# A softmax's division moved from the probabilities to the output, in the first self attention of a two-layer decoder

## The chip, the cores and the metric

The kernel is one program on the 8 cores of one Trainium2 chip. In the first attention each core works on 16 pairs of a head and a batch with all 256 tokens; core c then carries the 256 rows of batch c // 2 on and writes one half of them, 128 rows, at the end. The cores don't talk to each other. The metric is the device time in microseconds of the slowest core. A core has five engines with queues of their own, each worked off in order: TensorE (PE, with weight loads as PEld), VectorE (DVE), ScalarE (ACT), GpSimd (POOL) and SyncE (SP, which only issues DMAs here). They wait for each other through semaphores.

## The reference, cut to what matters

Two decoder layers, each of self attention, cross attention and a mixture of experts, each followed by a residual sum and a layer norm. The change touches the first self attention alone:

```python
scores = jnp.einsum('bhqd,bhkd->bhqk', Q, K) / jnp.sqrt(jnp.float32(hd))
...
scores = scores + jax.nn.sigmoid(et_gate) * tp + is_gate
attn = jax.nn.softmax(scores, axis=-1)
context = jnp.matmul(attn, V)
context = context.transpose(0, 2, 1, 3, 4).reshape(Bb, Tt, D)
return context @ Wo.T + bo
...
x = _layernorm(x + _L0_attn_ref(x, ...), axis=-1)
```

There are 16 heads of 8 dimensions, 256 tokens and 4 batches. The reference's transpose acts on the scores of five axes as the broadcast time bias leaves them, so that heads and batches change places in the output; a core therefore works on 16 pairs of a head and a batch. In this text such a pair is called a head, 0 to 15.

## The kernel before, in words

**Order.** `ORDER` is a list of steps, each a name with a kind (`a0` is the first self attention) and a number. Every engine has a table `part` of functions and walks the same list, taking the steps that it knows. So the list sets the order in every queue. For `a0` it is made by `attention` up to the scores of head 8, and then written out by hand in `MIDDLE`, where the end of the first attention is woven together with the start of the cross attention (`x0`).

**A head of a0.** GpSimd (the first three: VectorE) masks the queries for it, `mask`. TensorE makes the scores, 128 x 256 for each of two tiles of queries, into one PSUM bank of three, `scores`. VectorE adds the bias, keeps the negated scores in `PR` and takes their row minimum in the same instruction, `exps` on VectorE (L1041). ScalarE takes the exponential in place with a row sum by its accumulator, `exps` on ScalarE (L772). VectorE takes the sums' reciprocals (L1065) and scales the probabilities in place (L1067), `finish`. TensorE transposes them in four pieces into one PSUM bank of two, `turn` (L515), and ScalarE copies that to `PT` (L756).

**Four heads.** When four heads are copied, TensorE multiplies them with the values, `values` (L436): 32 products (4 residues of the tokens x 2 tiles of keys x 4 heads), whose weights are 32 columns wide and zero but for 8 of them, so that head j's output lands in the partitions 32j to 32j + 31 and residue r's in 8 of those. An fp32 product shows as two records, hence 64 records a group. ScalarE copies the 64 columns to `a0_heads`. After two groups `a0_out` multiplies with the output matrix, and VectorE adds the residual (`add`, L1114) and takes the layer norm (`var`, `normed`), once for each of the two tiles of rows.

**What stands beside it.** `x0_turn` transposes the first tile of normed rows, `x0_query` and `x0_scores` begin the cross attention with it. `BUSY` puts products whose results nobody reads ahead of some steps, two ahead of `x0_turn 0` and two ahead of `x0_query 0`. Bank 5 alone takes the output of `values` (`OUTS`), banks 3 and 4 the turns (`TURNS`), 0 to 2 the scores (`SCORES`). `banks.take` waits until a bank's last reader is through.

The chip's other stages, `f0`, `d1`, `x1` and `f1`, follow and aren't touched.

Of the kernel before, what the change touches and what calls it, by code (L numbers as in the profile page):

```python
# [75 lines left out]
def attention(kind, items, mask_ahead):  # L76


    rounds = []
    for i in range(-1, items + 3):  # L80
        r = []
        if 0 <= i + mask_ahead < items and i + mask_ahead >= FIRST_MASKS:
            r.append(("mask", kind, i + mask_ahead))
        if i + 1 < items:
            r.append(("scores", kind, i + 1))
        if 0 <= i < items:
            r.append(("exps", kind, i))
        if 0 <= i - 1 < items:
            r.append(("finish", kind, i - 1))
        if 0 <= i - 2 < items:  # L90
            r.append(("turn", kind, i - 2))
        if i >= 3 and (i - 3) % G4 == G4 - 1:
            r.append(("values", kind, (i - 3) // G4))
        if r:
            rounds.append(r)
    return rounds
# [7 lines left out]


MIDDLE = """
scores a0 9, exps a0 8, scores a0 10, turn a0 6, finish a0 7, mask a0 12, exps a0 9, finish a0 8, turn a0 7,
mask a0 13, scores a0 11, finish a0 9, turn a0 8, exps a0 10, scores a0 12, values a0 1, mask a0 14, exps a0 11,
turn a0 9, finish a0 10, exps a0 12, mask a0 15, a0_out 0, scores a0 13, finish a0 11, add a0 0, turn a0 10,
scores a0 14, var a0 0, exps a0 13, finish a0 12, turn a0 11, scores a0 15, finish a0 13, exps a0 14, exps a0 15,  # L110
turn a0 12, normed a0 0, values a0 2, x0_turn 0, turn a0 13, finish a0 14, finish a0 15, x0_turned 0, turn a0 14,
turn a0 15, values a0 3, x0_query 0, a0_out 1, x0_queried 0, add a0 1, x0_scores 0 0, var a0 1, x0_biased 0 0,
normed a0 1, x0_scores 0 1, x0_turn 1, x0_less 0 0, x0_turned 1, x0_biased 0 1, x0_query 1, x0_exp 0 0, x0_queried 1,
x0_less 0 1, x0_probs 0 0, x0_scores 1 0, x0_biased 1 0, x0_placed 0 0, x0_exp 0 1, x0_scores 1 1, x0_less 1 0,
# [143 lines left out]
def decoder(nc, I, out):  # L258
    with ExitStack() as ctx:
        def sb(name, shape, dt=F32):  # L260
            return ctx.enter_context(nc.sbuf_tensor(name, shape, dt))
# [37 lines left out]
        sums = sb("sums", [P, H, QT, 2])  # L299
        recip = sb("recip", [P, H, QT, 2])  # L300
        a0_vals = sb("a0_vals", [P, QT, H, 2 * PADV + HD])
        a0_heads = sb("a0_heads", [P, QT, US, 2, AS])
        bias_neg = sb("bias_neg", [P, QT, T])
        gates = sb("gates_", [P, 4])
# [65 lines left out]
        masked = sem("masked")  # L370
        least_new = sem("least_new")
        exp_new = sem("exp_new")
        probs_new = sem("probs_new")
        masked_p = sem("masked_p")
        joined_new = sem("joined_new")
        recip_new = sem("recip_new")
# [57 lines left out]
        def _(pe):  # L434
# [65 lines left out]
            def turn(kind, s):  # L500
                if kind == "a0":
                    pe.wait_ge(arrived["second"], N_IN)
                    pe.wait_ge(probs_new, s + 1)
                elif kind == "d1":
                    pe.wait_ge(joined_new, s + 1)
                else:
                    banks.await_read(pe, ("a", kind, s))
                i = banks.take(pe, ("t", kind, s), TURNS)
                if kind == "x1":
                    for kb in range(X1B):  # L510
                        last = pe.transpose(PS[:, i, kb * P:(kb + 1) * P], PR[:, s % RING, kb * P:(kb + 1) * P], ident)  # L511
                else:
                    for kt in range(QT):
                        for qt in range(QT):
                            last = pe.transpose(PS[:, i, kt * T + qt * P:kt * T + (qt + 1) * P],  # L515
                                                probs(kind, s, qt)[:, kt * P:(kt + 1) * P], ident)
                last.then_inc(banks.full[i], 1)

            def values(kind, g):
# [12 lines left out]
                if kind == "a0":  # L532

                    n = US * AS
                    for r in range(RS):
                        for kt in range(QT):
                            for j in range(G4):
                                s = G4 * g + j
                                last = mm(PS[STRIP * j:STRIP * (j + 1), i, 0:n],
                                          a0_vals[:, kt, s, PADV - HD * r:PADV - HD * r + STRIP],  # L540
                                          PT[:, s % RING, kt * T + r * n:kt * T + (r + 1) * n],
                                          r == 0 and kt == 0, r == RS - 1 and kt == QT - 1)
                elif kind == "d1":
                    for kt in range(QT):
                        for j in range(G4):
                            s = G4 * g + j
                            last = mm(PS[STRIP * j:STRIP * (j + 1), i, 0:T], d1_vals[:, kt, s, :],
                                      PT[:, s % RING, kt * T:(kt + 1) * T], kt == 0, kt == QT - 1)
                else:
                    for kb in range(X1B):  # L550
                        for j in range(G4):
                            s = G4 * g + j
                            last = mm(PS[STRIP * j:STRIP * (j + 1), i, 0:P], x1_vals[:, kb, s, :],
                                      PT[:, s % RING, kb * P:(kb + 1) * P], kb == 0, kb == X1B - 1)
# [198 lines left out]
        def _(act):  # L753
# [13 lines left out]
            def exps(kind, s):  # L767
                if kind == "a0":

                    banks.await_read(act, ("a", kind, s))  # L770
                    for qt in range(QT):
                        last = act.activation(probs(kind, s, qt), probs(kind, s, qt), ACT.Exp, scale=-1.0,  # L772
                                              bias=least[:, s, qt, 0:1], accum_out=sums[:, s, qt, 0:1])
                    last.then_inc(exp_new, 1)
                elif kind == "d1":
                    if 2 * s >= RING:
# [26 lines left out]

            def values(kind, g):
                if kind == "a0":
                    copy_out(("o", kind, g), a0_heads[:, g // 2, :, g % 2, :],
                             lambda i: PS[:, i, 0:US * AS].rearrange("p (u a) -> p u a", a=AS))
                elif kind == "d1":
                    if g >= 2:
                        banks.await_read(act, ("o", kind, g - 2))  # L810
                    copy_out(("r", g), d1_rT[:, g % 2, :], lambda i: PS[:, i, 0:T])
# [71 lines left out]
        def _(pool):  # L883
# [8 lines left out]
            pool.memset(neghalf[:, :], -0.5)  # L892
            pool.memset(shift[:, :], TOP)
            pool.memset(a0_vals[:, :, :, :], 0.0)
            pool.memset(x0_vb[:, :, :, :], 0.0).then_inc(zeroed, 1)
            pool.memset(d1_vals[:, :, :, :], 0.0).then_inc(zeroed, 1)
            pool.memset(x1_vals[:, :, :, :], 1.0).then_inc(zeroed, 1)
# [71 lines left out]
        def _(dve):  # L969
# [90 lines left out]
                                             accum_out=least[:, s, 0, 0:1]).then_inc(least_new, 1)  # L1060

            def finish(kind, s):
                if kind == "a0":
                    dve.wait_ge(exp_new, s + 1)
                    link(dve.reciprocal(recip[:, s, :, 0], sums[:, s, :, 0]))  # L1065
                    for qt in range(QT):
                        last = dve.tensor_scalar(probs(kind, s, qt), probs(kind, s, qt), recip[:, s, qt, 0:1], None,  # L1067
                                                 ALU.mult)
                    last.then_inc(probs_new, 1)
                elif kind == "d1":  # L1070
                    if s == H - 1:
                        for part in range(2):
                            weight_of_second(s, part)
# [22 lines left out]
                dve.tensor_copy(PT[:, s % RING, 0:w], PS[:, i, 0:w]).then_inc(banks.free[i], 1)  # L1096

            def values(kind, g):
                if kind == "d1":
                    banks.await_read(dve, ("r", g))  # L1100
                    i = banks.await_full(dve, ("o", kind, g))
# [336 lines left out]
```

## Time and profile before

| what | us |
|---|---|
| median of 3 runs (lowest to highest) | 204.73 (204.34 to 205.49) |
| the profiled execution's own time | 205.11 |
| its span on the slowest core, 1, from the first to the last instruction | 203.3 |
| spans of the 8 cores | 199.6 to 203.3 |

The profiled execution is one of the program's, and its times carry over to the others up to the scatter of the first line. The span is shorter than the time by what lies around the instructions. In the rows below a stretch is given in microseconds from the core's first instruction. Ends of matrix products are modelled, so a product's price is best read from the distance between starts. The granted clock is TensorE's, where 1.00 is 2.4 GHz and 0.50 is 1.2 GHz.

### The profile page before, as it was taken

Reading aid. Unit: us, or ns where it says so; the run is one execution under the profiler, and the core shown is the slowest. Engines: PE = TensorE matmul, PEld = TensorE weight load, DVE = VectorE, ACT = ScalarE, POOL = GpSimd, SP = SyncE. Lnnn points to the kernel's source line nnn. Section 1 sums busy time; section 2 is a strip of 40 time slices with the busy share of each in tenths; the row PEclk is TensorE's granted clock in tenths of the full one; section 3 lists DMA queues with packets and bytes.
Section 4 is the critical chain, followed back from the end, with each engine's and each line's share of the span. In section 5 each row is a group of like instructions: output and inputs, shape, how many; then the busy total and the mean of one; then the engine's idle time right before and its main releaser. Section 6 shows DMA issues by size and latency. Waiting matters only on the chain.

```text
span 203.3 us, 4214 instructions; the slowest of 8 cores (199.6 to 203.3 us)
## 1 busy us (share of the span) xinstructions
PE 170.9 (84%) x1460; PEld 139.3 (69%) x1460; DVE 133.7 (66%) x460; ACT 103.8 (51%) x317; POOL 57.0 (28%) x78
## 2 busy tenths in 40 slices
PE   0599989969799897998998998995788988689991
PEld 0279867757479896997866766773585666467881
DVE  0367998850876267654899897996165966443744
ACT  2146778780145921413798789797202555514220
POOL 8076393100201002016999980000012000011001
PEclk9999999996999999999999999999799999999999
DMA  5999980000000000000000000000000000000000
GB/s 146 275 314 322 347 308 10 0 3 3 0 0 5 0 0 0 3 0 2 3 0 3 0 0 3 0 0 2 3 0 0 2 3 0 0 3 0 0 3 15
DMA packets 1029, 9.04 MB, mean 44 GB/s; under 512 B 112, under 2 KB 240, under 8 KB 496
## 3 DMA queue, kind: packets, MB, share of 16 engines
q1 hardware_dynamic: 1008, 8.77, 13.4%
q8 instruction: 12, 0.20, 0.4%
q14 instruction: 9, 0.07, 0.1%
HBM read 8.70 MB, written 0.07 MB: 43 GB/s over the span
## 4 chain that ended last, share of the span: by engine, by line
PE 37%; DVE 28%; issue 17%; ACT 13%; DMA 3%; POOL 2%; POOLq 0%; DVEq 0%; ACTq 0%
PE PS L436 29%; DVE least L1049 6%; DVE PR L1077 5%; ACT PR L782 5%; PE PS L515 3%; DMA of_first<-in_first 3%; ACT PT L756 3%; PE PS L511 2%; ACT PR L772 2%; DVE PR L1041 1%; DVE acc L1230 1%; DVE QB L1179 1%; PE PS L449 1%; DVE x_mx L1182 1%; DVE d_c L1032 1%
## 5 line engine op out<-in xcount | busy, mean ns | idle before, releaser
L436 PE MATMUL PS<-k_all,QB 128*128 128x256 f32 x192 | 50.7, 409 | 3.1 <-ACT PR L782 2.0
L436 PEld LDWEIGHTS PS<-k_all,QB 128*128 128x128 f32 x192 | 35.7, 201 | 13.3 <-ACT PR L782 6.2
L782 ACT ACTIVATE PR<-PS,least 128x256 f32<-128x256 f32 x64 | 29.5, 474 | 9.5 <-DVE least L1049 9.3
L931 POOL TENSOR_TENSOR rstd<-ve,neghalf 128x1 f32<-128x1 f32 x9 | 5.0, 552 | 93.2 <-DVE ve L1121 93.2
L925 POOL TENSOR_SCALAR QB<-q_neg,of_first 128x256 f32<-128x256 f32 x30 | 27.4, 930 | 1.7 <-DVEq L1254 1.7
L756 ACT COPY PT<-PS 128x512 f32<-128x512 f32 (+1 forms) x40 | 22.4, 561 | 5.1 <-PE PS L515 3.5
L515 PE MATMUL PS<-of_second,PR 128*128 128x128 f32 x128 | 19.9, 280 | 4.6 <-DVE PR L1077 2.3
L1049 DVE TENSOR_REDUCE least<-PS 128x2 f32<-128x512 f32 x32 | 21.4, 670 | 1.6 <-PE PS L436 1.6
L436 PE MATMUL PS<-of_second 128*128 128x128 f32 x160 | 21.2, 282 | 1.1 <-DVEq L1181 1.1
L515 PEld LDWEIGHTS PS<-of_second,PR 128*128 128x128 f32 x128 | 15.6, 143 | 9.1 <-issue 4.3
L436 PEld LDWEIGHTS PS<-of_second 128*128 128x128 f32 x160 | 19.5, 196 | 2.4 <-DVEq L1181 2.1
L772 ACT ACTIVATE PR<-PR,least 128x256 f32<-128x256 f32 x32 | 16.0, 500 | 9.8 <-DVE least L1041 9.6
L1077 DVE SCALAR_TENSOR_TENSOR PR<-PR,d_c 128x256 f32<-128x256 f32 x32 | 16.0, 541 | 0.6
L1067 DVE TENSOR_SCALAR PR<-PR,recip 128x256 f32<-128x256 f32 x32 | 13.3, 457 | 0.6
L1041 DVE CUSTOM_DVE_ANT_0 PR<-PS,bias_neg 128x256 f32<-128x256 f32 x32 | 12.0, 417 | 1.6 <-PE PS L436 1.6
L782 ACT ACTIVATION_READ_ACCUMULATOR PR<-PS,least 128x1 f32 x64 | 13.0, 204 | 0.0
L919 POOL TENSOR_SCALAR QB<-q_neg,of_first 128x256 f32<-128x256 f32 x13 | 11.9, 933 | 0.0
L436 PE MATMUL PS<-x_keys,QB 128*128 128x319 f32 x32 | 11.4, 449 | 0.3 <-DVE QB L1021 0.3
L793 ACT ACTIVATE PR<-PS,least 128x319 f32<-128x319 f32 x16 | 8.5, 532 | 6.0 <-DVE least L1057 5.9
L935 POOL TENSOR_TENSOR rstd<-ve,neghalf 128x2 f32<-128x2 f32 x2 | 1.4, 710 | 30.3 <-DVE ve L1137 30.3
L436 PE MATMUL PS<-of_first 128*32 128x256 f32 (+1 forms) x32 | 3.8, 453 | 6.9 <-DMA of_first<-in_first 6.9
L436 PE MATMUL PS<-fT,of_sixth 128*128 128x128 f32 x72 | 9.3, 276 | 0.0
(191 smaller groups left out, 283.1 us busy)
## 6 DMA issues: line engine op xcount, KB each, us to landing
of_sixth<-in_sixth SPq DMA_DIRECT2D x1, 3456.0 KB, 28.6
of_fourth<-in_fourth SPq DMA_DIRECT2D x1, 2056.0 KB, 16.2
of_fifth<-in_fifth SPq DMA_DIRECT2D x1, 1057.0 KB, 19.5
of_third<-in_third SPq DMA_DIRECT2D x1, 1025.0 KB, 9.7
of_first<-in_first SPq DMA_DIRECT2D x1, 586.0 KB, 6.1
of_second<-in_second SPq DMA_DIRECT2D x1, 320.0 KB, 6.7
out<-X SPq DMA_DIRECT2D x1, 64.0 KB, 1.6
```

Source lines behind the costliest of these rows:

```text
L436: return pe.matmul(o, l, r, start=start, stop=stop, skip_group_check=True)
L515: last = pe.transpose(PS[:, i, kt * T + qt * P:kt * T + (qt + 1) * P], probs(kind, s, qt)[:, kt * P:(kt + 1) * P], ident)
L756: act.copy(dst, src(i)).then_inc(banks.free[i], 1)
L772: last = act.activation(probs(kind, s, qt), probs(kind, s, qt), ACT.Exp, scale=-1.0, bias=least[:, s, qt, 0:1], accum_out=sums[:, s, qt, 0:1])
L782: last = act.activation(PR[:, (2 * s + qt) % RING, j * T:(j + 1) * T], PS[:, i, j * T:(j + 1) * T], ACT.Exp, scale=-1.0, bias=least[:, s, ...
L793: act.activation(PR[:, s % RING, 0:X1K], PS[:, i, 0:X1K], ACT.Exp, scale=-1.0, bias=least[:, s, 0, 0:1]).then_inc(banks.free[i], 1)
L919: pool.tensor_scalar(QB[:, s, :], q_neg[:, 0, :], mask[:, m:m + 1], None, ALU.mult).then_inc(masked_p, 1)
L925: last = pool.tensor_scalar(QB[:, 2 * s + j, :], q_neg[:, s // (H // 2), :], mask[:, (2 * s + j) % H:(2 * s + j) % H + 1], None, ALU.mult)
L1041: last = dve.tensor_tensor_reduce(out=probs(kind, s, qt), in0=PS[:, i, qt * T:(qt + 1) * T], in1=bias_neg[:, qt, :], scale=1.0, scalar=HIG ...
L1049: dve.tensor_reduce(least[:, s, qt, :], PS[:, i, :].rearrange("p (j t) -> p j t", j=2), AX.X, ALU.min).then_inc(least_new, 1)
L1067: last = dve.tensor_scalar(probs(kind, s, qt), probs(kind, s, qt), recip[:, s, qt, 0:1], None, ALU.mult)
L1077: last = dve.scalar_tensor_tensor(out=p1, in0=p2, scalar=d1_c[:, s, qt:qt + 1], in1=p1, op0=ALU.mult, op1=ALU.add)
```

## The change

The probabilities of `a0` stay as ScalarE leaves them, without a division and without a row sum. `finish` is gone for `a0`, with its 16 entries in the order, and `turn` waits for ScalarE's exponentials instead of VectorE's scaling. `values` makes two sets of 32 products into the same bank: first one with ones in the places of the values, into columns 64 to 127, which gives each output element's row sum in the same partition and 64 columns further; then the old one into columns 0 to 63. VectorE takes the reciprocal of the sums into `a0_r` and multiplies the output with it into `a0_heads`; ScalarE's copy of it is gone. GpSimd fills `a0_ones` at the start. The order of the steps that remain is what it was.

```diff
-        if 0 <= i - 1 < items:
+        if 0 <= i - 1 < items and kind == "d1":
             r.append(("finish", kind, i - 1))
...
-scores a0 9, exps a0 8, scores a0 10, turn a0 6, finish a0 7, mask a0 12, exps a0 9, finish a0 8, turn a0 7,
-mask a0 13, scores a0 11, finish a0 9, turn a0 8, exps a0 10, scores a0 12, values a0 1, mask a0 14, exps a0 11,
-turn a0 9, finish a0 10, exps a0 12, mask a0 15, a0_out 0, scores a0 13, finish a0 11, add a0 0, turn a0 10,
-scores a0 14, var a0 0, exps a0 13, finish a0 12, turn a0 11, scores a0 15, finish a0 13, exps a0 14, exps a0 15,
-turn a0 12, normed a0 0, values a0 2, x0_turn 0, turn a0 13, finish a0 14, finish a0 15, x0_turned 0, turn a0 14,
+scores a0 9, exps a0 8, scores a0 10, turn a0 6, mask a0 12, exps a0 9, turn a0 7,
+mask a0 13, scores a0 11, turn a0 8, exps a0 10, scores a0 12, values a0 1, mask a0 14, exps a0 11,
+turn a0 9, exps a0 12, mask a0 15, a0_out 0, scores a0 13, add a0 0, turn a0 10,
+scores a0 14, var a0 0, exps a0 13, turn a0 11, scores a0 15, exps a0 14, exps a0 15,
+turn a0 12, normed a0 0, values a0 2, x0_turn 0, turn a0 13, x0_turned 0, turn a0 14,
 turn a0 15, values a0 3, x0_query 0, a0_out 1, x0_queried 0, add a0 1, x0_scores 0 0, var a0 1, x0_biased 0 0,
...
+        a0_ones = sb("a0_ones", [P, 2 * PADV + HD])
+        a0_r = sb("a0_r", [P, 2, US * AS])
...
                     pe.wait_ge(arrived["second"], N_IN)
-                    pe.wait_ge(probs_new, s + 1)
+                    pe.wait_ge(exp_new, s + 1)
...
                     n = US * AS
-                    for r in range(RS):
-                        for kt in range(QT):
-                            for j in range(G4):
-                                s = G4 * g + j
-                                last = mm(PS[STRIP * j:STRIP * (j + 1), i, 0:n],
-                                          a0_vals[:, kt, s, PADV - HD * r:PADV - HD * r + STRIP],
-                                          PT[:, s % RING, kt * T + r * n:kt * T + (r + 1) * n],
-                                          r == 0 and kt == 0, r == RS - 1 and kt == QT - 1)
+                    for o, w in ((n, None), (0, a0_vals)):
+                        for r in range(RS):
+                            rows = slice(PADV - HD * r, PADV - HD * r + STRIP)
+                            for kt in range(QT):
+                                for j in range(G4):
+                                    s = G4 * g + j
+                                    last = mm(PS[STRIP * j:STRIP * (j + 1), i, o:o + n],
+                                              a0_ones[:, rows] if w is None else w[:, kt, s, rows],
+                                              PT[:, s % RING, kt * T + r * n:kt * T + (r + 1) * n],
+                                              r == 0 and kt == 0, r == RS - 1 and kt == QT - 1)
...
                         last = act.activation(probs(kind, s, qt), probs(kind, s, qt), ACT.Exp, scale=-1.0,
-                                              bias=least[:, s, qt, 0:1], accum_out=sums[:, s, qt, 0:1])
+                                              bias=least[:, s, qt, 0:1])
...
                 if kind == "a0":
-                    copy_out(("o", kind, g), a0_heads[:, g // 2, :, g % 2, :],
-                             lambda i: PS[:, i, 0:US * AS].rearrange("p (u a) -> p u a", a=AS))
-                elif kind == "d1":
+                    return
+                if kind == "d1":
...
+            pool.memset(a0_ones[:, 0:PADV], 0.0)
+            pool.memset(a0_ones[:, PADV + HD:2 * PADV + HD], 0.0)
+            pool.memset(a0_ones[:, PADV:PADV + HD], 1.0)
...
-                if kind == "a0":
-                    dve.wait_ge(exp_new, s + 1)
-                    link(dve.reciprocal(recip[:, s, :, 0], sums[:, s, :, 0]))
-                    for qt in range(QT):
-                        last = dve.tensor_scalar(probs(kind, s, qt), probs(kind, s, qt), recip[:, s, qt, 0:1], None,
-                                                 ALU.mult)
-                    last.then_inc(probs_new, 1)
-                elif kind == "d1":
+                if kind == "d1":
...
             def values(kind, g):
+                if kind == "a0":
+                    n = US * AS
+                    i = banks.await_full(dve, ("o", kind, g))
+                    link(dve.reciprocal(a0_r[:, g % 2, :], PS[:, i, n:2 * n]))
+                    dve.tensor_tensor(a0_heads[:, g // 2, :, g % 2, :], PS[:, i, 0:n].rearrange("p (u a) -> p u a", a=AS),
+                                      a0_r[:, g % 2, :].rearrange("p (u a) -> p u a", a=AS),
+                                      ALU.mult).then_inc(banks.free[i], 1)
```

## Rows read from the trace of the kernel before

**Rows 1.** The page: busy time, share of the span and instructions of each engine.
```profile
PE 170.9 (84%) x1460; PEld 139.3 (69%) x1460; DVE 133.7 (66%) x460; ACT 103.8 (51%) x317; POOL 57.0 (28%) x78
```
**Rows 2.** Core 1 by stretch: length; PE, PEld, DVE, ACT, POOL busy (instructions); clock; DMA.
```profile
24.10:34.90 10.80, 9.48 (x168) 7.46 (x168) 10.09 (x41) 8.47 (x28) 7.98 (x8) 1.00 0.53 191
34.90:42.80 7.90, 7.58 (x130) 6.32 (x129) 6.83 (x34) 6.01 (x22) 0.98 (x2) 1.00 0.01 2
42.80:46.20 3.40, 1.32 (x9) 0.86 (x9) 1.16 (x5) 2.84 (x8) 0.00 (x0) 1.00 0.00 0
46.20:49.60 3.40, 3.40 (x70) 3.05 (x70) 0.00 (x0) 0.21 (x1) 0.00 (x0) 0.50 0.02 5
```
**Rows 3.** Core 1's timeline of TensorE: start, length, line, operation, count, idle before.
```profile
23.45 0.60 PE L515 MATMUL PS<-of_second,PR 128*128 128x128 f32 x4
...
38.21 0.60 PE L515 MATMUL PS<-of_second,PR 128*128 128x128 f32 x4
38.65 1.03 PE L436 MATMUL PS<-k_all,QB 128*128 128x256 f32 x4
39.51 0.60 PE L515 MATMUL PS<-of_second,PR 128*128 128x128 f32 x4
40.43 1.10 PE L436 MATMUL PS<-PT,a_vals 128*32 128x64 f32 x64 [0.32 <-ACT PT L756]
41.46 0.71 PE L436 MATMUL PS<-of_second 128*128 128x128 f32 x4
...
42.30 0.60 PE L515 MATMUL PS<-of_second,PR 128*128 128x128 f32 x4
```
**Rows 4.** Core 1 by line, 9.3 to 52: count, busy us, mean ns of one, idle before.
```profile
L772 ACT ACTIVATE PR<-PR,least 128x256 f32<-128x256 f32 x32 | 16.0, 500 | 9.8 <-DVE least L1041 9.6
...
L1067 DVE TENSOR_SCALAR PR<-PR,recip 128x256 f32<-128x256 f32 x32 | 13.3, 457 | 0.6
L1041 DVE CUSTOM_DVE_ANT_0 PR<-PS,bias_neg 128x256 f32<-128x256 f32 x32 | 12.0, 417 | 1.6 <-PE PS L436 1.6
...
L772 ACT ACTIVATION_READ_ACCUMULATOR PR<-PR,least 128x1 f32 x32 | 6.0, 187 | 0.0
L436 PE MATMUL PS<-PT,a_vals 128*32 128x64 f32 x256 | 5.2, 244 | 1.5 <-ACT PT L756 1.4
...
L1065 DVE RECIPROCAL recip<-sums 128x2 f32<-128x2 f32 x16 | 2.6, 160 | 1.3 <-ACT PR L772 1.2
```
**Rows 5.** Core 1's timeline, end of the stage.
```profile
43.72 0.58 ACT L756 COPY PT<-PS 128x512 f32<-128x512 f32 x1
43.86 1.22 PE L515 MATMUL PS<-of_second,PR 128*128 128x128 f32 x8 [0.96 <-ACT PT L756]
...
46.20 1.93 PE L436 MATMUL PS<-PT,a_vals 128*32 128x64 f32 x64 [1.12 <-ACT PT L756]
...
50.79 0.29 DVE L1114 TENSOR_TENSOR y<-PS,XB 128x128 f32<-128x128 f32 x1 [0.68 <-PE PS L436]
```
**Rows 6.** Core 0's timeline, end of the stage.
```profile
44.41 1.10 PE L436 MATMUL PS<-PT,a_vals 128*32 128x64 f32 x64 [1.04 <-ACT PT L756]
...
46.30 1.08 PE L436 MATMUL PS<-of_third,a_heads 32*32 32x128 f32 x32
...
47.45 0.29 DVE L1114 TENSOR_TENSOR y<-PS,XB 128x128 f32<-128x128 f32 x1 [0.68 <-PE PS L436]
```
**Rows 7.** Core 7, the last stretch of Rows 2, same columns.
```profile
46.20:49.60 3.40, 2.64 (x98) 2.46 (x102) 0.35 (x1) 0.61 (x2) 0.00 (x0) 1.00 0.02 5
```
**Rows 8.** Span and mean granted clock of two cores.
```profile
core 1: 203.3 us, clock 0.983
...
core 7: 202.3 us, clock 0.983
```
**Rows 9.** The whole run by line: a reciprocal and a sum of 64 columns, both from PSUM.
```profile
L1194 DVE RECIPROCAL x_rs<-PS 128x16 f32<-128x16 f32 x2 | 0.5, 252 | 0.4 <-PE PS L436 0.4
L1163 DVE TENSOR_TENSOR x_vb<-PS,of_third 64x64 f32<-64x64 f32 x2 | 0.4, 218 | 0.0
```

More of the change, by code:

```diff
@@ L372, in decoder @@
         exp_new = sem("exp_new")
-        probs_new = sem("probs_new")
         masked_p = sem("masked_p")
```

## The prediction, made before the changed kernel was run

> **What bounds the kernel now.** The page's table of engines comes first [rows 1]: TensorE is busy 84% of the span and VectorE 66%, but that is a mean over six layers, so the next view is busy time by stretch, in the first self attention alone [rows 2]. The reader should watch how the bound passes on. From 24.10 to 34.90 us VectorE is busy 10.09 of 10.8 us and TensorE 9.48; from 42.80 to 46.20 TensorE has 1.32 of 3.4, VectorE 1.16 and ScalarE 2.84; from 46.20 to 49.60 TensorE is busy throughout, at a granted clock of 0.50, and the others stand. So VectorE sets the pace in the middle, ScalarE the last four turns, TensorE the end. TensorE's timeline [rows 3] gives prices by differences of starts, since ends are modelled: a turn is 0.44 (38.21 to 38.65), the scores of a head 0.87 (38.65 to 39.51), the values of four heads 1.03 (40.43 to 41.46), filler and turn of X 0.84 (41.46 to 42.30, of which 0.72 is work). The list by line [rows 4] prices the rest.
>
> The end of the stage is the add after the second output product: VectorE's next work, `x0_biased`, stands behind it in its queue, and what that reads, `x0_scores`, stands behind the output product in TensorE's. On core 1 the add starts at 50.79, 4.59 after the last values at 46.20 [rows 5]. On core 0 the same stretch takes 3.04 (44.41 to 47.45) [rows 6]. The difference of 1.55 is the clock: core 1's granted clock of 0.50 is 1.2 GHz, half of full, and came after TensorE had done 1.32 us of work in 3.4 [rows 2]. The same view shows the fall on cores 1, 3 and 4 and on no other. The slowest core sets the time: 203.3 us on core 1 [rows 8]. Core 7 had full clock in that stretch [rows 7] and took 202.3 all the same; with a mean clock of 0.983 [rows 8] its slow stretch lies elsewhere.
>
> **The change, part by part.** *VectorE* loses 32 scalings of 457 ns, 13.3 us, and 16 reciprocals, 2.6 us [rows 4]. In the middle a head costs it two `exps` steps (0.42 each), a reciprocal and two scalings, 1.9 us; afterwards 0.8. It stops being the bound. *ScalarE* loses 32 accumulator reads (187 ns each in the records, 6.0 us) [rows 4] and four copies; an exp without the read is not in this stage, so I bound the gain by nothing and 0.19, and it counts for nothing either way, since ScalarE will wait for TensorE. *GpSimd* gets three memsets; it stands idle in the load phase, so nothing. No DMA is added or moved, and SP's queue is untouched.
>
> *TensorE* gains four sets of 64 records of the shape that is there 256 times [rows 4]. The price of a second set behind the first: at least 0.87, since a 256-column record takes 0.217 (0.87 for four) and 64 columns a quarter of that, in four strips side by side (64 x 0.054 / 4); at most the 1.10 that the group's busy time shows. I take 1.03, the first set's own pitch.
>
> *The divide* (reciprocal of 64 columns in PSUM, then a product) replaces a ScalarE copy of 0.21. The reciprocal isn't in the trace at this width. Below, it costs no less than 0.25, the one on 16 columns of PSUM [rows 9]; above, 160 ns for 2 columns and 252 for 16 [rows 4, 9] make 6.6 ns a column, so 0.57 for 64. I take 0.45, nearer the upper, as the slope is the only hint of a width. The product is 0.22, as the 64-column one out of PSUM [rows 9]. With 0.12 from the last record to VectorE's start and 0.1 for links, heads are ready 0.9 after the values end.
>
> The Trainium skill (VectorE: DVE Perf Modes, "First, the fixed hardware budget") says that reciprocal is an iterative divide with a repeat count of 8; at its 0.96 GHz my estimate by that page is 8.3 ns a column, 0.65 for 64, and the last add 0.2 later than in the sum below. The slope of 6.6 ns in rows 9 and 4 lies close to that; no row shows 64 columns.
>
> Now the queue. TensorE's queue is fixed in order, so I walk it from the end of turn 4, 23.45 + 4 x 0.11 = 23.89 [rows 3], to turn 13, which starts at 42.30 now. In between stand scores 8 to 15 (8 x 0.87 = 6.93), turns 5 to 12 (8 x 0.44 = 3.50), three values groups at 2.06 (6.18), one output product (1.0), filler and turn of X (0.72), some 0.3 for changes of shape, and a wait of 0.4 before that output product, as the divide takes 0.9 and only a turn of 0.49 stands in front of it: 19.0. Turn 13 then starts at 42.9, 0.6 later than now. TensorE has become the bound: three added sets (3.1 us) and the 0.4 fill all of its idle time of 1.6 and more up to there [rows 2], plus the gaps that modelled ends hide.
>
> What makes up for it lies behind. Turn 13 is now copied only at 43.72, since ScalarE is held by exps 15 (fed by VectorE late), one more copy and the values copy; with VectorE fast, scores 15 are done at 39.7 by the walk, VectorE's step adds 0.9 and ScalarE's two exps (0.5 each [rows 4]) end by 41.6, so ScalarE is free and the copy starts 0.6 after the turn does, at 43.5. From that copy to the last values takes 2.48 now (43.72 to 46.20) [rows 5], through three more copies and their waits, unchanged. The last values start at 46.0: 0.2 earlier than now.
>
> Does the new wait on VectorE cost? By the walk values 1 end at 34.2. Their divide stands in VectorE's queue ahead of exps 11, and VectorE idles until then; heads at 35.1, exps 11 on VectorE 0.8 and on ScalarE 1.0 more, 36.9. Turn 11, which needs it, comes up at 38.4: 1.5 us of cover. Divide 0 (values 0 end at 26.0) holds VectorE's exps 7 to 27.7; scores 10, which needs that bank, is due at 28.2. Divide 2 holds nobody. If the cover were gone, each microsecond beyond it would be paid in full.
>
> Tail: the second set of group 3, +1.03. The divide is ready 0.9 behind it, and TensorE has filler and a query product of 0.86 there now (values 44.41 + 1.03, output product 46.30) [rows 6]: +0.1. So at the add: -0.17 + 1.03 + 0.1 = +0.96 at equal clock.
>
> The clock decides the sign. TensorE's gaps before the last values now are 1.1 and 1.3 us on core 1; afterwards turns 13 and 14 adjoin and one gap of 1.2 to 1.4 remains. I expect no fall on cores 1, 3 and 4: -1.55 there, -0.6 net. Core 7, without that fall, pays +0.96. Slowest core: 203.2 if a core stands like 7 (-0.1), 202.7 if none does (-0.6). Middle: -0.35.
>
> The profiled execution took 205.11 us, 1.8 beyond its span, and lies 0.38 above the median of 204.73. Forecast: 205.11 - 0.35 = 204.76 on its scale, **204.4 us** as a median; this case's own range 203.7 to 205.1.
>
> **Rivals.** *The clock falls again on a late core.* For it: the last gap stays, and cores differ in when they fall. Against: the larger gaps ahead of it close. Price: -0.17, the second set between 1.03 and 2.06 (half clock); as the slow stretch was 3.4 us long on core 1 the rest runs at full clock, and I take 1.15: +1.0, 205.7.
>
> *Slower: TensorE's idle time is not VectorE's.* If the turns wait for ScalarE's copies and for the two turn banks, the gaps stay and the sets come on top: values 3 starts 3.1 late, the tail adds 1.1, the clock falls as before: +4.2 in full, 208.9; with half of the gaps staying +2.1, 206.8. For it: before turn 14 TensorE waits for a copy now [rows 5]. Against: VectorE is 93% busy (10.09 of 10.8) where the gaps start [rows 2]. It decides once TensorE idles more than 1.5 us between 24 and 43.
>
> *Faster: the second set costs 0.87.* Three sets bring the last values 0.48 forward, the tail 0.16, and no core stands like core 7: -0.6 - 0.64 = -1.25, 203.5. Against: one group's pitch is 1.03 in the record, strips and all.
>
> **How the numbers follow.** Forecast 0.50, clock again 0.20, idle not VectorE's 0.18, cheap sets 0.12. 0.5%, about what a measurement of this kernel can tell, is 1.0 us: 203.7 to 205.8. Faster: 0.10 from the cheap sets, 0.12 from the forecast's low edge (all three medians spread over 1.1 us): 0.22. Slower: 0.17 from the third, 0.09 from the clock, 0.02 from the forecast: 0.28. Same: 0.50. The range, 203.3 to 206.9, leaves out most of the slower rival and little of the faster.
>
> **What would show it.** Turn 13 at 42.9 on core 1 and values 3 at 46.0 (less any shift of the first load) show the queue right; 128 records per group in 2.06 show the set; an output product within 0.1 of the query product's end shows the divide hidden; clock 1.00 on all cores behind values 3 shows the clock. VectorE should be under 8 us busy in 24 to 35. I am wrong if turn 13 is past 44 (bound missed), or if the fall stays on the slowest core (sign missed).

## The result, and the profile after

The changed kernel takes 214.41 us (median of 4 runs, 213.56 to 215.80); the kernel before, run beside it, 205.11 (204.34 to 205.62). The ratio is 1.0458, with a 95% interval of 1.0372 to 1.0544: slower by 9.3 us, far outside the forecast's range (203.3 to 206.9) and past its slower rival (208.9). The profiled execution took 215.8. A ratio is taken against runs of the kernel before that were made beside, without the runs in which the cores of one die ran slower, so it need not be the quotient of two medians given here.

The engines of the changed kernel, from its page; the columns are those of [rows 1], then the queue that carries instructions (packets, MB, share), then the group of products that [rows 4] showed with 1.5 us of idle time in front:

```profile
PE 175.8 (82%) x1716; PEld 144.0 (67%) x1716; DVE 122.8 (57%) x420; ACT 100.2 (47%) x281; POOL 56.9 (27%) x81
...
q8 instruction: 14, 0.23, 0.4%
...
L437 PE MATMUL PS<-PT,a_vals 128*32 128x64 f32 x256 | 5.0, 220 | 7.6 <-issue 7.6
```

VectorE lost 10.9 us of work and ScalarE 3.6, the way that was planned, and TensorE got 256 records of products (128 products of two records each) with as many weight loads. Then come two things that no step of the forecast held. The values' group has 7.6 us of idle time, put down to "issue", which is time in which the engine waited for nothing that the profile shows. And the instruction queue carried 14 packets, where the same line of the page of before has 12:

```profile
q8 instruction: 12, 0.20, 0.4%
```

Spans and mean granted clock of three cores of the changed kernel; core 1 and 7 were at 203.3 and 202.3 [rows 8]:

```profile
core 1: 213.7 us, clock 0.966
...
core 3: 214.0 us, clock 0.966
...
core 7: 212.4 us, clock 0.974
```

Every core is late: the 8 spans run from 208.8 to 214.0. TensorE's timeline on core 3, the slowest, with the columns of [rows 3], shows where, first in group 0, then in group 3:

```profile
23.30 0.60 PE L516 MATMUL PS<-of_second,PR 128*128 128x128 f32 x4
23.83 1.10 PE L437 MATMUL PS<-PT,a_ones 128*32 128x64 f32 x64
24.74 1.06 PE L437 MATMUL PS<-PT,a_vals 128*32 128x64 f32 x61
31.66 0.42 PE L437 MATMUL PS<-PT,a_vals 128*32 128x64 f32 x3 [5.85 <-issue]
32.01 2.08 PE L437 MATMUL PS<-k_all,QB 128*128 128x256 f32 x4
...
53.94 1.10 PE L437 MATMUL PS<-PT,a_ones 128*32 128x64 f32 x64 [1.04 <-ACT PT L759]
54.83 1.09 PE L437 MATMUL PS<-PT,a_vals 128*32 128x64 f32 x61
57.62 0.30 PE L437 MATMUL PS<-PT,a_vals 128*32 128x64 f32 x3 [1.70 <-issue]
```

A set of 64 equal records, with all its operands there, breaks off after the 61st, for 5.85 us in group 0 and 1.70 in group 3. All eight cores break off at these two places. Numbered from 0 in the order of their starts, with matrix products, weight loads and the waits on semaphores in TensorE's queue together, TensorE's records break off before no. 443 and before no. 1467: 1024 apart. From one record's start to the next the first stop is 3.9 (core 0) to 6.7 us (core 5), the second 1.65 to 1.92.

What ends the first? DMA queues of core 3 in two stretches (23 to 29.2, then 29.2 to 30.3): kind, packets, MB, share of the 16 engines.

```profile
q1 hardware_dynamic: 73, 2.02, 101.2%
...
q1 hardware_dynamic: 14, 0.25, 56.9%
q8 instruction: 1, 0.02, 5.1%
```

Up to 29.2 the bulk loads fill all 16 DMA engines, and no packet of instructions moves. Then one does, of 16 KB; it lands at 30.2, and TensorE goes on 1.45 us later. Core 3 by stretch, columns of [rows 2], shows what the stop leaves behind:

```profile
24.00:25.70 1.70, 1.70 (x125) 1.65 (x118) 0.22 (x2) 1.40 (x3) 1.70 (x2) 1.00 0.86 244
25.70:31.60 5.90, 0.11 (x7) 0.00 (x0) 0.00 (x0) 0.00 (x0) 5.90 (x7) 0.75 0.75 261
31.60:35.00 3.40, 3.34 (x12) 2.71 (x12) 2.17 (x9) 0.93 (x3) 0.10 (x1) 0.50 0.00 0
35.00:38.50 3.50, 3.50 (x20) 3.06 (x20) 1.78 (x10) 2.37 (x6) 0.00 (x0) 0.92 0.02 7
```

In the stop no product runs, VectorE stands too, and afterwards TensorE works at a granted clock of 0.50 (1.2 GHz) to 35.

### The profile page after: what moved, and what is told of

Read it like the earlier page. It is cut to its first block, busy times and chain, and to the rows that moved or that the text cites. A ratio compares the mean times of both kernels' runs of the same rounds, so it can differ in the third digit from the quotient of the medians.

```text
span 214.0 us, 4653 instructions; the slowest of 8 cores (208.8 to 214.0 us)
## 1 busy us (share of the span) xinstructions
PE 175.8 (82%) x1716; PEld 144.0 (67%) x1716; DVE 122.8 (57%) x420; ACT 100.2 (47%) x281; POOL 56.9 (27%) x81
## 4 chain that ended last, share of the span: by engine, by line
PE 42%; DVE 24%; issue 18%; ACT 10%; DMA 3%; POOL 1%; POOLq 0%; DVEq 0%; ACTq 0%
PE PS L437 34%; DVE least L1054 6%; DVE PR L1075 5%; ACT PR L785 5%; PE PS L516 4%; DMA of_first<-in_first 3%; ACT PT L759 2%; PE PS L512 2%; DVE acc L1235 1%; DVE QB L1184 1%; PE PS L450 1%; DVE x_mx L1187 1%; DVE d_c L1037 1%; DVE PT L1094 1%; DVE X L1130 1%
## 5 line engine op out<-in xcount | busy, mean ns | idle before, releaser
L437 PE MATMUL PS<-k_all,QB 128*128 128x256 f32 x192 | 51.9, 416 | 3.1 <-ACT PR L785 2.0
L437 PEld LDWEIGHTS PS<-k_all,QB 128*128 128x128 f32 x192 | 36.3, 204 | 13.8 <-ACT PR L785 6.2
L775 ACT ACTIVATE PR<-PR,least 128x256 f32<-128x256 f32 x32 | 14.6, 503 | 19.0 <-DVE least L1046 19.0
L437 PE MATMUL PS<-of_second 128*128 128x128 f32 x160 | 20.6, 278 | 1.1 <-DVEq L1186 1.1
L437 PEld LDWEIGHTS PS<-of_second 128*128 128x128 f32 x160 | 19.0, 192 | 2.2 <-DVEq L1186 2.0
L516 PEld LDWEIGHTS PS<-of_second,PR 128*128 128x128 f32 x128 | 16.2, 146 | 6.4 <-DVE PR L1075 2.6
L1100 DVE RECIPROCAL a_r<-PS 128x64 f32<-128x64 f32 x4 | 2.2, 558 | 20.1 <-PE PS L437 20.1
L437 PE MATMUL PS<-PT,a_vals 128*32 128x64 f32 x256 | 5.0, 220 | 7.6 <-issue 7.6
L437 PEld LDWEIGHTS PS<-PT,a_vals 128*32 128x32 f32 x256 | 4.2, 110 | 7.9 <-issue 7.9
```

Of the source, the lines that this page charges most:

```text
L437: return pe.matmul(o, l, r, start=start, stop=stop, skip_group_check=True)
```

## Experiments

Theory 1: TensorE's instructions come in blocks of 256 (16 KB), the next one being fetched when the one before it is entered. The added products use up a block before the next has landed: in group 0 because the bulk loads delay the packet, in group 3 because 256 instructions are over faster than a block comes. Rival 1: the second set itself stops TensorE. Rival 2: the divide on VectorE, or the clock, is the loss.

**The block edge moved by 128 instructions** (`a_shift`), with unread products at the start, where TensorE waits for the first load:

```diff
             def a0_project():
+                pe.wait_ge(zeroed, 1)
+                for _ in range(32):
+                    mm(PS[0:STRIP, REST[0], 0:HD], a0_vals[:, 0, 0, 0:STRIP], a0_vals[:, 0, 0, 0:HD])
                 pe.wait_ge(arrived["first"], N_IN)
```

> The changed kernel with 32 unread products of zeros (128 TensorE instructions) put in front of its first projection, where TensorE waits for the first load anyway. Theory 1, instruction supply: the blocks of 256 TensorE instructions begin 128 instructions earlier in the kernel's own work. The block that came late in group 0 is asked for at the time of own record 59 instead of 187 (core 3: 14.3 instead of 23.5) and is needed at own record 315 (24.7), so the stop of 3.9 to 6.7 us in the values set of group 0 goes, and the one of 1.7 to 1.9 us in group 3 too, since its block is asked for during the work before group 3. Time 204 to 207, against 214.4. Rival 1, the second set itself stops TensorE (its bank, its accumulation, what it waits for): the stop stays at the 61st product of the values set of groups 0 and 3, time 213 to 216. Rival 2, the divide on VectorE or the lower clock costs the time: the stops are a consequence, and the time stays above 211.

Measured: 205.33 us, ratio to before 0.9998 (0.9959 to 1.0038). Work added at the start takes 9 us away. Core 3 in group 0, and then core 1 at the end of the stage:

```profile
25.98 1.10 PE L437 MATMUL PS<-PT,a_ones 128*32 128x64 f32 x64
26.90 1.08 PE L437 MATMUL PS<-PT,a_vals 128*32 128x64 f32 x64
27.91 1.13 PE L437 MATMUL PS<-k_all,QB 128*128 128x256 f32 x4
...
46.79 1.10 PE L437 MATMUL PS<-PT,a_ones 128*32 128x64 f32 x64 [1.04 <-ACT PT L762]
47.68 1.10 PE L437 MATMUL PS<-PT,a_vals 128*32 128x64 f32 x64
48.72 0.71 PE L437 MATMUL PS<-of_second 128*128 128x128 f32 x4
49.26 0.39 PE L437 MATMUL PS<-x_xT,of_third 128*128 128x128 f32 x2
49.92 1.07 PE L437 MATMUL PS<-of_third,a_heads 32*32 32x128 f32 x32 [0.27 <-DVE a_heads L1104]
```

The values sets run through, 64 of 64, in group 0 and group 3 alike, on all cores. Cores 2 and 7 keep a smaller stop, of 0.69 us from start to start, inside the first output product; it too lies at the edge of a block, before record 955 (443 + 2 x 256). Core 2:

```profile
33.27 0.63 PE L437 MATMUL PS<-of_third,a_heads 32*32 32x128 f32 x14 [0.53 <-DVE a_heads L1104]
34.33 0.84 PE L437 MATMUL PS<-of_third,a_heads 32*32 32x128 f32 x18 [0.42 <-issue]
```

The second set, the divide and the order of the work are all still there, so neither rival holds as the cause of the 9 us. On core 3 record 187, where the block ahead of no. 443 begins, is reached at 12.7 instead of 23.5, and the packet of the next block starts at 22.36 and has landed 3.3 us before record 443 is reached.

**The same on the kernel before** (`b_shift`).

> The kernel before with the 32 unread products of zeros in front of its first projection, as a control for the shifted kernel. Theory 1: no stop by the instruction blocks was seen in the kernel before, so nothing to win: 204 to 206. If the products themselves help (a higher clock at the start) or harm, this run is off by as much, and the shifted kernel has to be compared with it. Rivals 1 and 2 expect 204 to 206 as well.

Measured: 205.24 us, ratio 0.9984 (0.9938 to 1.0029). The products help nothing where there is no stop to remove. They bring a small one: core 7 waits 0.38 us at record 443, cores 1 and 6 wait 0.1.

**The edge moved by 32 instructions** (`a_shift8`: `range(8)` in place of `range(32)`).

> The changed kernel with 8 unread products of zeros in front (32 TensorE instructions instead of 128). Theory 1: the block edge falls on own record 411 instead of 443, so the stop in group 0 moves from the 61st to the 29th product of the values set; its block is asked for at own record 155 instead of 187, 2.4 us earlier on core 3 (21.1 for 23.5), so the stop is about 2 us shorter (2 to 4.5 us). In group 3 the edge before is crossed at own record 1179 instead of 1211, 3.5 us earlier (core 0: 47.6 for 51.1), so the stop there goes wholly. Time 208 to 211. Rival 1, the second set itself: the stop stays after the 61st product, both times, and the time at 213 to 216.

Measured: 215.87 us (two runs), ratio 1.0523 (1.0466 to 1.0581). Core 3, three places:

```profile
24.34 0.84 PE L437 MATMUL PS<-PT,a_vals 128*32 128x64 f32 x45
29.67 0.85 PE L437 MATMUL PS<-PT,a_vals 128*32 128x64 f32 x19 [4.48 <-issue]
...
48.81 0.38 PE L437 MATMUL PS<-of_second 128*128 128x128 f32 x1
50.13 0.49 PE L437 MATMUL PS<-of_second 128*128 128x128 f32 x3 [0.94 <-issue]
...
54.55 0.87 PE L437 MATMUL PS<-PT,a_vals 128*32 128x64 f32 x45
57.26 0.53 PE L437 MATMUL PS<-PT,a_vals 128*32 128x64 f32 x19 [1.84 <-issue]
```

The stop has moved from after 61 records to after 45: 16 records of products and their 16 weight loads, just the 32 instructions put in front. It still lies before record 443 of the list, and the later ones before 1211 (443 + 3 x 256) and 1467 (443 + 4 x 256). That is theory 1 at its sharpest; rival 1 would have kept 61. (The expectation had taken 32 off 61 and said the 29th; of 32 instructions only 16 are records of products.) But the time missed, at 216 instead of 208 to 211, in two ways. The first stop is not 2 us shorter: 1.6 to 6.2 us over the cores, since the packet waited up to 7.9 us behind the loads (core 0: entered at 20.20, packet at 28.14). And the block of record 1467 was no longer the only one to come late: the edge at 1211 now falls right behind group 2's two sets, which used up a block in 2.0 us on core 3 (1.21 to 1.87 us of stop over the cores). So the stop in group 3 did not go either. I had looked only one edge back.

**The second set alone** (`b_ones`): the kernel before, with sums, division and copies as they were, and the second set unread.

```diff
-                    for r in range(RS):
...
+                    for o, w in ((n, None), (0, a0_vals)):
+                        for r in range(RS):
...
+                                    last = mm(PS[STRIP * j:STRIP * (j + 1), i, o:o + n],
+                                              a0_ones[:, rows] if w is None else w[:, kt, s, rows],
```

> The kernel before with the second set of products (ones in place of the values) added into the other half of the same bank, ahead of the values, read by nobody; sums, division on VectorE and copies by ScalarE stay as they were. Theory 1: TensorE's list is that of the changed kernel, so it stops at the same record, 443, in group 0, and at 1467 in group 3, unless VectorE's slower start of the turns lets the block arrive first (record 443 was reached at 28 to 33 before). Since VectorE holds back turn 4 until about 29, the stop in group 0 is 0 to 3 us and the time 207 to 212. Rival 2, the divide behind the products and the loss of the sums are what costs: no stop over 1 us, time 205 to 207. Rival 1, the second set itself stops TensorE: 4 to 7 us in group 0, 212 to 216.

Measured: 214.21 us, ratio 1.0429 (1.0340 to 1.0519). Core 3:

```profile
25.59 1.09 PE L437 MATMUL PS<-PT,a_vals 128*32 128x64 f32 x61
31.55 0.43 PE L437 MATMUL PS<-PT,a_vals 128*32 128x64 f32 x3 [4.87 <-issue]
...
54.41 1.09 PE L437 MATMUL PS<-PT,a_vals 128*32 128x64 f32 x61
56.93 0.30 PE L437 MATMUL PS<-PT,a_vals 128*32 128x64 f32 x3 [1.43 <-issue]
```

The loss is there without the divide, so the divide isn't its cause. For theory 1 the time was expected at 207 to 212, and came out longer: I had thought that a busy VectorE would let the block arrive first. But group 0's values stand in the queue ahead of the turns that VectorE holds back (on core 3 they start at 23.96 before, 24.70 here). And the kernel before reaches record 443 at 31.3 to 34.4, not at 28 to 33 as the expectation has it. Taken alone this run suits rival 1 as well; its own control decides.

**The same with 128 instructions in front** (`b_ones_shift`).

> The kernel before with the unread second set and the 32 unread products of zeros in front. Instruction supply: the block of record 443 is asked for at 13 to 14 and lands by 23, so both stops go, and what is left of the second set beside VectorE's unchanged division is its own 1.03 us behind the last turn, plus up to 2 us of the other groups: 205 to 207.5, some 8 us under the same kernel without the products in front (214.2). If the second set cost its time in another way than by the blocks: above 211.

Measured: 206.23 us, ratio 1.0030 (0.9993 to 1.0068). The sets run through on seven cores, as on core 3 in group 0:

```profile
23.59 1.10 PE L437 MATMUL PS<-PT,a_ones 128*32 128x64 f32 x64
24.48 1.10 PE L437 MATMUL PS<-PT,a_vals 128*32 128x64 f32 x64
```

Core 7 stops in a set for 0.38 us, at record 443, where the packet came 8.9 us after the block before was entered; cores 0, 6 and 7 wait some 0.4 at record 955. With the edges out of the way the second set costs 0.3%, which the interval doesn't tell from nothing; the blocks cost some 8 us (214.21 - 206.23). So rival 1 is out too.

**The sixth load later** (`a_defer`), in the changed kernel, so that fewer loads stand beside the packet:

```diff
             for p in PACKS:
+                if p == "sixth":
+                    sp.wait_ge(x_new, X_NEW[("f0", 1)])
                 sp.dma_start(packs[p][:, :], I[p]).then_inc(arrived[p], 16)
```

> The changed kernel with the sixth load issued only when the normalised rows of the first feed-forward part's second half exist (about 90 us) instead of behind the fifth. Theory 1: a block of instructions that is asked for while the loads run waits 3.8 to 5.8 us for its packet (core 0: asked 21.89, packet 25.72; core 3: asked 23.47, packet 29.30), and 0.7 us later on (core 0: 38.48 to 39.22). With fewer loads in the queues the first stop shrinks to 0 to 3 us; the second, in group 3, has no load beside it and stays at 1.7 to 1.9 us. Time 208 to 212. Rival 1, the second set itself: both stops stay, 213 to 216. Rival 2, the divide or the clock: 212 to 216.

Measured: 208.39 us, ratio 1.0114 (1.0057 to 1.0171). Core 0, group 0 and group 3:

```profile
24.08 1.06 PE L439 MATMUL PS<-PT,a_vals 128*32 128x64 f32 x61
26.30 0.30 PE L439 MATMUL PS<-PT,a_vals 128*32 128x64 f32 x3 [1.16 <-issue]
...
47.60 1.09 PE L439 MATMUL PS<-PT,a_vals 128*32 128x64 f32 x61
50.12 0.30 PE L439 MATMUL PS<-PT,a_vals 128*32 128x64 f32 x3 [1.43 <-issue]
```

The two causes come apart. The loads are over at 19.6 to 21.5 us instead of 31 to 33, and the first stop, which was 3.9 to 6.7 us, is now 0.1 to 1.9 (the 0.1 on core 3); the second, which has no load beside it, is 1.64 to 2.19. Even without a load a block is too slow for two sets back to back.

**The controls.** The kernel before with the late sixth load (`b_defer`):

> The kernel before with the sixth load issued at about 90 us: the control for the changed kernel with that edit. Theory 1: no stop by the blocks in the kernel before, so the time is that of before, 204 to 206. If the later load itself is worth something (or costs, because the weights arrive late for the second feed-forward part), it shows here: 202 to 204, or 206 to 208.

Measured: 205.09 us, ratio 0.9993 (0.9963 to 1.0023): the load's place is worth nothing by itself. The changed kernel with both edits (`a_both`):

> The changed kernel with the 32 unread products in front and the sixth load issued at about 90 us. Theory 1: the shifted kernel has no stop left, so the later load can win only what the loads cost otherwise (the late start of the first load's users is the same): 203.5 to 205.5, the same as the shifted kernel within 0.7%. If late instruction blocks of other engines (VectorE, ScalarE) also cost something, it is 1 to 2 us faster than the shifted one.

Measured: 205.57 us, ratio 1.0020 (0.9988 to 1.0053), no stop in any set: once the blocks are in time, the late load adds nothing.

These are the first block's times on core 3, worked out from the trace: the start of record 187 (where the block before is entered), of the packet, and of record 443, and the gap there.

| kernel | record 187 | packet | record 443 | gap |
|---|---|---|---|---|
| before | 23.48 | 29.48 | 33.37 | 0.00 |
| changed | 23.47 | 29.30 | 31.66 | 6.07 |
| changed, 128 in front | 12.71 | 22.36 | 26.81 | 0.00 |
| changed, sixth load late | 21.25 | 20.96 | 23.46 | 0.10 |

The kernel before has this packet as late as the changed one. But it reaches record 443 only at 33.37, 2.7 us after the packet has landed (30.65); the changed kernel is there at 25.59, 4.6 us before the landing (30.20).

**A version with few instructions** (`v2`). The unnormalised probabilities and the division of the output stay; the reciprocals come into the output's layout by two products per group (8 instructions for 128):

```diff
+                    pe.wait_ge(rb_new, g + 1)
+                    for qt in range(QT):
+                        last = mm(PS[:, i, n:2 * n], a0_rb[:, g % 2, qt, :, :].rearrange("p j w -> p (j w)"), a0_sel[:, :],
+                                  qt == 0, qt == QT - 1)
...
+            def a0_weigh(g):
...
+                link(dve.reciprocal(recip[:, hs, :, 0], sums[:, hs, :, 0]))
+                for qt in range(QT):
+                    last = dve.tensor_tensor(a0_rb[:, g % 2, qt, :, :], recip[:, hs, qt, 0:1].to_broadcast([P, G4, STRIP]),
+                                             a0_own[:, qt, :].unsqueeze(1).to_broadcast([P, G4, STRIP]), ALU.mult)
```

> A version that keeps the unnormalised probabilities and the division of the output, but not the second set: ScalarE's exps sum the rows as in the kernel before, VectorE takes the reciprocals of a group's 16 columns and spreads them over a tile of 128x2x128 that holds each head's own columns, and two products with a stacked identity (8 TensorE instructions instead of 128 in a group) bring them into the output's layout beside the values; VectorE copies them and multiplies. Theory 1: TensorE's list is 32 instructions longer than before instead of 512, so no block comes late (no stop over 1 us), and of the 4 x 1.03 us of second sets some 3.5 us go against the shifted kernel, unless VectorE or ScalarE takes over as the bound: 200.5 to 203.5. If the gap of the shifted kernel to the forecast's walk is not TensorE's but that of the other engines: 204 to 206, no gain over before.

Measured: 202.98 us, ratio 0.9903 (0.9864 to 0.9941): 1% faster than the kernel before, and clear of noise. Core 0, end of the stage, which answers to [rows 6]:

```profile
42.75 1.10 PE L441 MATMUL PS<-PT,a_vals 128*32 128x64 f32 x64 [1.04 <-ACT PT L765]
43.78 0.66 PE L441 MATMUL PS<-a_sel,a_rb 128*128 128x64 f32 x4
44.28 0.66 PE L441 MATMUL PS<-of_second 128*128 128x128 f32 x4
44.78 0.39 PE L441 MATMUL PS<-x_xT,of_third 128*128 128x128 f32 x2
45.22 1.08 PE L441 MATMUL PS<-of_third,a_heads 32*32 32x128 f32 x32
```

The group's two products take 0.50 where the second set takes 0.89, and the output product waits for nothing. From the start of values 0 to the start of values 3 it takes 20.8 to 21.1 us (21.8 to 22.0 before), from there to the add 3.60 on every core (3.04, or 4.6 where the clock fell).

Its margin is thin, 1.5 to 2.5 us from the block's landing to its use (2.7 to 4.7 in the kernel before), with a gap of 0.28 us at record 443 on core 7. So I tried it with the 128 instructions in front (`v2_shift`) and with the late load (`v2_defer`):

> The version with the reciprocals brought in by two products, and the 32 unread products in front. In that version the block of record 443 is used 1.5 to 2.5 us after its packet (3.3 to 4.7 in the kernel before), and on two cores TensorE waits 0.09 and 0.28 us at it: almost no stop is left to remove. Instruction supply: 202 to 203.5, the same as without the products within 0.5%. If blocks of TensorE still cost something there that the gaps do not show: 200.5 to 202.

Measured: 202.77 us, ratio 0.9890 (0.9829 to 0.9951).

> The version with the reciprocals brought in by two products, and the sixth load issued at about 90 us. Instruction supply: as with the products in front, no stop to remove, 202 to 203.5. The kernel before with the same edit stayed where it was (0.9993), so the later load by itself is expected to be worth nothing.

Measured: ratio 0.9881 (0.9812 to 0.9949). Neither adds to the gain: the version has no stop worth removing.

## Why the prediction was wrong

**The step that failed** is in the part on TensorE: "*TensorE* gains four sets of 64 records", priced by their pitch alone, with "No DMA is added or moved" one paragraph above. These 256 records with their weight loads are 512 instructions, two blocks of 16 KB, and the page of before has a queue for them. No row was read on how far ahead of its use a block lands. It could have been: on core 3 the packet of before starts at 29.48, and group 0's added 128 instructions bring record 443 from 33 us to the end of the values set, which by the forecast's own walk is 26. The step should have read: TensorE stops there until that packet has landed, at about 31 (it went on at 31.66). Its price on core 3, beside the shifted kernel: from values 0 to values 3 it takes 30.11 against 22.36 us, of which 6.25 is the stop (the pair of sets takes 8.19 us instead of 1.93) and the rest, 1.5, goes with the half clock behind it (0.50 from 31.6 to 35); from values 3 to the add 6.75 against 4.26, of which 1.98 is the second stop and the rest, 0.5, goes with the clock again (0.61 from 59 to 61). Together 10.24, and the spans differ by 10.6.

The other steps can be judged on the shifted kernel, on core 1, which has no stop there.

*VectorE stops being the bound: right.* From 24.10 to 34.90 on core 1, columns of [rows 2], where VectorE had 10.09:

```profile
24.10:34.90 10.80, 10.80 (x299) 9.51 (x298) 4.61 (x23) 6.70 (x16) 8.20 (x8) 1.00 0.56 191
```

*The price of a set: a little high.* A pair of sets takes 1.92, not 2.06: 0.89 to 0.92 for the first, 1.01 to 1.04 for the second. The cheap rival had the price nearly right.

*The walk: 0.3 too short.* It starts at turn 4. From there turn 13 should have come 19.45 later (23.45 to 42.9) and came 19.71 later (23.99 to 43.70); values 3 came 22.80 later instead of 22.58. Larger errors cancel in it. The three pairs of sets were 0.4 cheaper than walked. Against that, the wait of the first output product for the divide, costed at 0.4, is 1.21 from the turn ahead of it, less the turn's 0.44 to 0.49: 0.7 to 0.8. And the output product takes 1.17 (35.85 to 37.02) instead of 1.0.

```profile
34.64 0.66 PE L519 MATMUL PS<-of_second,PR 128*128 128x128 f32 x4
35.85 1.24 PE L437 MATMUL PS<-of_third,a_heads 32*32 32x128 f32 x32 [0.55 <-DVE a_heads L1104]
```

*The divide: mis-sized by 0.1.* VectorE on core 1:

```profile
48.84 0.56 DVE L1103 RECIPROCAL a_r<-PS 128x64 f32<-128x64 f32 x1 [4.78 <-PE PS L437]
49.44 0.22 DVE L1104 TENSOR_TENSOR a_heads<-PS,a_r 128x64 f32<-128x64 f32 x1
```

The reciprocal takes 0.56, at the upper bound of 0.57 that the slope of [rows 4, 9] gave, where I had taken 0.45; so at the end of the stage the divide is not hidden within 0.1: the output product waits 0.27 for it. The 0.65 that I had estimated by the Trainium skill (VectorE: DVE Perf Modes, "First, the fixed hardware budget") is past the measured value, and the row decides.

*The tail and the clock: right.* From values 3 to the add the sum gave 3.04 + 1.03 + 0.1 = 4.17; it takes 4.25 or 4.26 on all eight cores, so the fall that stretched it to 4.59 on core 1 [rows 5] is gone from cores 1, 3 and 4, as forecast. In the changed kernel as it stands, though, the stops bring half clock of their own.

*The sign without the stops: no change.* The forecast was -0.3 us; the ratio of 0.9998 (0.9959 to 1.0038) holds that, and no change or a loss of up to 0.8 us as well.

Of the rivals, "TensorE's idle time is not VectorE's" gave the nearest time, 208.9, for a reason that did not hold: in the shifted kernel the sets fill the idle time. Its test, TensorE idle for more than 1.5 us between 24 and 43, would have fired all the same. None named a wait inside a set.

## What to carry to other kernels

Count the instructions of a change as well as their time, weight loads too: each 256 of them on TensorE are a 16 KB packet that has to land in time, and the profile's page counts the packets. Before adding some hundred instructions ahead of a stage, look in the trace for when the next packet lands against when its first instruction is needed, above all while bulk loads run; a cover of 2.7 to 4.7 us went with a single added set. Two broad products did the work of 32 narrow ones in each group here, and that, not a better place for the block edge, made the change pay.

## What the runs showed of the hardware

In all kernels that stop, the stops lie 256 instructions, or a multiple of that, apart (443, 955, 1211, 1467), the waits on semaphores in the queue counted. After a stop TensorE goes on 1.2 to 1.6 us after the packet has landed. How soon a packet starts differs. With the loads over it was 0.7 to 1.4 us after the block before was entered at two edges of the changed kernel (955 and 1211; core 0: 45.79 to 46.63). With the loads running it was 3.8 to 6.4 us in the changed kernel, and with 128 in front anything from 0.6 (core 5) to 9.7 (core 3). In the kernel with 32 in front, a block that was asked for without a load beside it was in use 3.2 to 3.9 us after the block before was entered (record 1211), while two sets of 128 instructions are over in 1.92.

The Trainium skill (Runtime: NRT & Kernel Launch, "Instruction fetch mechanics") describes refills in blocks of 16 KiB, 256 instructions, through a DMA queue that the sequencer drives; the distances above agree. It also says that the cost of crossing a block's edge is mostly hidden; here 1.7 to 6.7 us of it were not, and the measurement decides.

What triggers the request stays open. At record 1467 the packet came 2.4 us after the block before was entered, and in the kernel with 32 in front 4.4 to 5.1; in both, TensorE waited in between for the copy of a turn, and on core 3 the packet started 0.9 to 1.0 us after that wait was over. A request that is held up while the engine waits would fit these two, but not the block behind the first stop in the changed kernel with the late load. There the loads are over and TensorE works on without a gap, and the packet still starts 4.4 us after record 443 on all eight cores (core 0: 26.30 to 30.73). Nor is the entry of the block before a sharp mark: on core 3 of that kernel the packet starts 0.3 us ahead of record 187 (20.96 and 21.25).
